# Norm statistics queued some gaps behind their reads, and the softmax denominators copied whole

## The chip, the cores and the metric

The kernel runs on the 8 cores of one Trainium2 chip. Each core takes 4 of the 32 sequences of 2048 tokens and does everything for them; nothing is exchanged between cores. The metric is the device time of the slowest core in microseconds (us), as the median of several executions.

## The reference

One transformer layer on x of 32 x 2048 x 1024, in float32. The parts that matter here:

```
def _layernorm(x):  (x - mean) / sqrt(var + 1e-5)
def _L0_attn_ref(x, ...):
    q, k, v = x @ W + b, as 16 heads of 64
    attn = softmax(q k^T / sqrt(64))
    return (attn @ v) @ Wo + bo
def _L0_ffn_ref(x, ...):
    h = silu(x @ wg^T) * (x @ wu^T)          # 1024 -> 3072, weights dequantized by 1/127
    return h @ wd^T

x = x + layernorm(attn(layernorm(x)))
x = x + layernorm(ffn(layernorm(x)))
```

So there are four norms per token: one ahead of the attention (called LN1 here), one on its output, one ahead of the feed-forward part (LN3), and one on its output (the "final" norm).

## The kernel before

**Tiling.** A core has 8192 tokens, in 16 blocks of 512. The attention of a block goes by 8 pairs of heads; a pair goes by 8 steps, each with two key tiles. The program is one list of instructions per engine, written out by Python, and each engine takes its list strictly from the front: an instruction that waits holds up everything behind it on its engine.

**Phases and gaps.** Phase b runs the attention of block b. One step is `qk_step` (4 score matmuls into PSUM banks 0 to 3, 2 exponentials on ScalarE, L846) and `pv_step` (8 matmuls of values, L867, into bank 4, and 4 of ones, L877, into bank 5, which gives the softmax denominators). Between them lie two "gaps", so that a phase has 128 gaps; a pair ends in gap 14, 30, 46, ... 126. Into the gaps go chunks of 8 matmuls of the other stages: k, v and q projections of a later block (L476, L516), the output projection (L652), the gate and up matmuls of the feed-forward part of block b-1 (L696, gaps 80 to 127 in phases 1 to 11), its down projection (L784), and transposes of normed tiles (L429). In attention phases the chunks have two PSUM banks, 6 and 7, which they take in turn. A bank is free again when its reader has run: for a gate matmul that is `th_t` L708 on VectorE, which waits for the tanh on ScalarE (L705). Phases 2 to 10 are alike; phase 11 has no transposes for LN1 any more; phases 12 to 15 have no projections either. After the last phase come the rest of the output projection and of the feed-forward part.

**Background tasks.** Norms are generators in a list `bg`. `pump(n)` advances one of the first four tasks by a step, n times; it is called once or twice in each gap and once in each gate chunk, between the tanh and L708. A step that yields 0 made nothing, and the next task gets the turn. `ensure(task)` runs a task to its end at once. `tick()` counts `clock["t"]` up once for each chunk or empty gap; `defer(k, fn)` runs fn k ticks later, `flush()` runs all that is deferred at once.

**LN1.** `ln1_task` (L395) reads a tile of 128 tokens with `xin_load` (SyncE's queue, L392), takes statistics with two `bn_stats` (L343, L344) and one `bn_aggr` (L345) on VectorE, lets GpSimd make the reciprocal root (L352, L353) and applies it on VectorE (L371). Four tasks begin in gap 76 of a phase; their transposes lie in gaps 94, 95, 111 and 126. There are two places for tiles, and tile n+2 is read when tile n was applied. `fin_task` (L735) does the final norm: its statistics wait for ScalarE's copies of the down projection (L795).

**End of a pair.** `epilogue` (L888) sums the denominators of the two halves of the partitions: ScalarE copies each half of bank 5 into the other half of `ds_t` (L894, L896), VectorE copies bank 4 into `on_t` (L897) and adds bank 5 and `ds_t` into `dn_t` (L898). `norm` then takes four reciprocals (L906), one in each advance, and the product (L910). The next pair's value matmuls wait for L897, its ones matmuls for L898. `o_chunk` runs all pairs' `norm` to their end before the output projection of a block.

Of the kernel before, what the change touches and what calls it, by code (L numbers as in the profile page):

```python
# [98 lines left out]
def build_program(nseq=NSEQ):  # L99
# [219 lines left out]
    def advance(task):  # L319

        made = next(task["gen"], None)
        if made is None:
            task["done"] = True
            bg.remove(task)
        return made != 0

    def ensure(task):
        while not task["done"]:
            assert advance(task), "a task waits for a tile that is still held"


    st_i = {"n": 0}
# [42 lines left out]
    s_xin = [q.sem("s_xin%d" % i) for i in range(6)]  # L375
    xin_free = [None] * 6
    xin_tok = {}
    ln1_res = {}

    NX0 = 6  # L380
# [6 lines left out]
    def xin_load(n):  # L387
        if n >= 4 * nblk:
            return
        sl, xs = xin_place(n)  # L390
        row = 128 * n
        xin_tok[n] = q.dma(lambda e: e.dma_start(out=xs, in_=X[row:row + 128, :]), s_xin[sl],  # L392
                           [xin_free[sl]])

    def ln1_task(blk, t4):  # L395
        n = 4 * blk + t4
        while t4 >= 2 and not ln1_tasks[blk][t4 - 2]["done"]:
            yield 0
        sl, xs = xin_place(n)
        if n not in xin_tok:  # L400
            flush()
        k, t = stats(xs, [xin_tok[n]])
        t = rstd(k, t, 1.0)
        yield 1
        while lnb_slot(1) is None or (t4 > 0 and not ln1_tasks[blk][t4 - 1]["done"]):
            yield 0
        lsl = lnb_slot(1)
        t = apply_ln(k, t, xs, lsl)
        xin_free[sl] = t
        st_free[k] = t  # L410
        ln1_res[(blk, t4)] = (lsl, t)
        if n + NX0 < 16:
            defer(1, lambda: xin_load(n + NX0))
        elif n >= 16:
            defer(2, lambda: xin_load(n + 2))
        elif n >= 14:
            defer(2, lambda: xin_load(16 + n % 2))
# [147 lines left out]
    def of_take(who):  # L565

        sl = of_n["n"] % 3
        of_n["n"] += 1
        while of_busy[sl]:
            assert advance(of_task[sl]), "a norm cannot go on"  # L570
        of_busy[sl] = True
        of_slot[who] = sl

# [161 lines left out]
    def fin_task(blk, t4):  # L735
        n = 4 * blk + t4
        sl = n % 2
        fsl = of_slot[("f", blk, t4)]
        ft = of_ap(("f", blk, t4))
        xs = xf[:, sl * D:(sl + 1) * D]  # L740
        row = 128 * n
        k, t = stats(ft, f_tok[(blk, t4)])
        t = rstd(k, t, QSC * QSC)
        r4 = rs[:, 2 * k:2 * k + 1]
        r = rstd_of(k)
        m = mean_of(k)
        mr = mrk[:, n % 16:n % 16 + 1]
        t = q.pool(lambda e: e.tensor_scalar(r4, r, QSC, None, ALU.mult), [t])
        tm = q.pool(lambda e: e.tensor_tensor(m, m, r4, ALU.mult), [t])
        tm = q.pool(lambda e: e.tensor_tensor(m, m, mr, ALU.add), [tm, mrk_tok[(blk, t4)]])  # L750
        yield 1
        t = q.dve(lambda e: e.scalar_tensor_tensor(xs, ft, r4, xs, ALU.mult, ALU.add),
                  [t, xf_tok[(blk, t4)]])
        of_free[fsl] = t
        of_busy[fsl] = False
        yield 1
        t = q.dve(lambda e: e.tensor_scalar(xs, xs, m, None, ALU.subtract), [t, tm])
        st_free[k] = t

        def store():  # L760
            xf_free[sl] = q.dma(lambda e: e.dma_start(out=OUT[row:row + 128, :], in_=xs),
                                s_out[sl], [t])
        defer(2, store)
# [124 lines left out]
    def epilogue(P, tp):  # L888
        blk, pr = P // NPAIR, P % NPAIR
        if pr > 0:  # L890
            ensure(norm_tasks[blk][pr - 1])
        elif blk > 0:
            ensure(norm_tasks[blk - 1][7])
        q.act(lambda e: e.activation(ds_t[0:64, :], ps[64:128, 2560:3072], AF.Copy),  # L894
              [tp, on_free[0]])
        ta = q.act(lambda e: e.activation(ds_t[64:128, :], ps[0:64, 2560:3072], AF.Copy))  # L896
        to = q.dve(lambda e: e.tensor_copy(on_t, bank(4)), [tp, on_free[0]])  # L897
        tb = q.dve(lambda e: e.tensor_tensor(dn_t, bank(5), ds_t, ALU.add), [ta])  # L898
        pv_free["a"] = [to]
        pv_free["b"] = [tb]  # L900

        def norm():
            yield 1
            for c in range(4):
                d = dn_t[:, c * 128:(c + 1) * 128]
                t = q.dve(lambda e, d=d: e.reciprocal(d, d), [to, tb])  # L906
                yield 1
            while blk - 1 not in o_done:
                yield 0
            t = q.dve(lambda e: e.tensor_tensor(  # L910
                attn_t[:, pr * 512:(pr + 1) * 512], on_t, dn_t, ALU.mult), [t] + attn_free)
            on_free[0] = t
            attn_tok.setdefault(blk, []).append(t)
        norm_tasks.setdefault(blk, []).append(start_task(norm()))
# [196 lines left out]
    for c in post:  # L1111
        tick()
        pump(1)
        c.go()
    while bg:
        pump(1)
    flush()
    q.put("sync", lambda e: e.nop(), [xf_free[0], xf_free[1]])
# [54 lines left out]
```

How the kernel before makes its waits and increments, by code:

```python
            def body(eng):  # L73
                held = {}
                for fn, toks, sem, amt in steps:
                    for s, v in toks:
                        if held.get(s.name, 0) < v:
                            eng.wait_ge(s.handle, v)
                            held[s.name] = v
                    inst = fn(eng)
                    if sem is not None:
                        inst.then_inc(sem.handle, amt)
```

## Time and profile before

| | us |
|---|---|
| median of 3 executions | 4784.07 |
| the profiled execution | 4784.27 |
| its span on the slowest core (core 6) | 4782.7 |
| spans of all 8 cores | 4759.9 to 4782.7 |
| TensorE (PE) busy with matmuls on core 6 | 4462.7 |
| VectorE (DVE) busy | 2104.5 |
| ScalarE (ACT) busy | 2610.5 |

The span is the time from the first to the last instruction of a core. A row of the profile names an engine, a line of the kernel as L and its number, what is written and read, and often, in brackets or behind a bar, how long the engine was idle just before and what ended that.

### The profile page before, as it was taken

How to read it: one execution, taken by the hardware profiler on the slowest of the kernel's cores; microseconds unless marked ns; L12 is line 12 of the kernel's file. 1: busy time of each engine (PE TensorE's matmuls, PEld its weight loads, DVE VectorE, ACT ScalarE, POOL GpSimd, SP SyncE). 2: the span in 40 equal slices, each digit the busy share in tenths (PEclk: the TensorE clock that was granted, in tenths of full speed). 3: DMA queues.
4: the chain of work that ended last, by engine and by line, in shares of the span. 5: the costliest groups of instructions: out<-in, count | busy, mean ns of one | idle time of the engine just before them, and what ended most of it. 6: DMA issues, size and time to landing. Idle time of an engine off the chain costs nothing.

```text
span 4782.7 us, 83991 instructions; the slowest of 8 cores (4759.9 to 4782.7 us)
## 1 busy us (share of the span) xinstructions
PE 4462.7 (93%) x30720; PEld 1661.7 (35%) x30720; DVE 2104.5 (44%) x3115; ACT 2610.5 (55%) x3097; POOL 349.6 (7%) x828
## 2 busy tenths in 40 slices
PE   6887899999999999999999999999999999999999
PEld 3322233333333333333333333333333333333334
DVE  3334345453453534435344453444535454545453
ACT  1365655556565565655556555565555656565621
POOL 1001001010010100101000010000101010101010
PEclk9998999999999999999999999999999999999999
DMA  7478844444454353544435444453443343434332
GB/s 170 125 163 200 199 147 154 159 147 154 134 174 150 133 175 123 179 145 146 163 122 191 140 147 156 145 164 132 154 159 140 127 147 125 150 123 151 121 126 103
DMA packets 296400, 712.77 MB, mean 149 GB/s; under 512 B 93568, under 2 KB 142720, under 8 KB 295552
## 3 DMA queue, kind: packets, MB, share of 16 engines
q1 hardware_dynamic: 291360, 679.59, 42.8%
q0 software_dynamic: 4640, 27.79, 3.8%
q8 instruction: 257, 4.21, 0.4%
q14 instruction: 143, 1.17, 0.1%
HBM read 611.33 MB, written 138.41 MB: 157 GB/s over the span
## 4 chain that ended last, share of the span: by engine, by line
PE 82%; DMA 6%; DVE 5%; ACT 4%; issue 3%; SPq 1%; POOL 0%; DVEq 0%; ACTq 0%; POOLq 0%
PE ps L696 27%; PE ps L784 13%; PE ps L841 10%; PE ps L867 10%; PE ps L476 8%; PE ps L652 5%; PE ps L516 4%; PE ps L877 4%; DMA xin<-x 3%; ACT e_t L846 3%; DMA xr<-x 1%; DVE bst L343 1%; DVE bst L344 1%; DVE th_t L708 1%; DMA v_d<-vst 1%
## 5 line engine op out<-in xcount | busy, mean ns | idle before, releaser
L846 ACT ACTIVATE e_t<-ps 128x1024 bf16<-128x1024 f32 x2048 | 1974.8, 1023 | 1038.8 <-PE ps L841 1038.8
L696 PE MATMUL ps<-ln_t,ring 128*128 128x512 bf16 x6144 | 1442.7, 387 | 129.3 <-DVE th_t L708 107.6
L696 PEld LDWEIGHTS ps<-ln_t,ring 128*128 128x128 bf16 x6144 | 573.7, 99 | 960.4 <-issue 361.3
L784 PE MATMUL ps<-wd_t,h_t 128*128 128x512 bf16 x3072 | 703.3, 380 | 7.8 <-DVE h_t L714 6.5
L841 PE MATMUL ps<-kv_t 64*128 64x512 bf16 x4096 | 640.4, 384 | 62.8 <-ACT e_t L846 56.0
L867 PE MATMUL ps<-e_t,kv_t 128*32 128x512 bf16 x8192 | 633.9, 386 | 25.6 <-DVE on_t L897 25.6
L708 DVE SCALAR_TENSOR_TENSOR th_t<-th_t,ps 128x512 f32<-128x512 f32 x384 | 259.2, 675 | 797.4 <-ACT th_t L705 797.2
L705 ACT ACTIVATE th_t<-ps 128x512 f32<-128x512 f32 x384 | 229.3, 597 | 457.1 <-PE ps L696 454.8
L906 DVE RECIPROCAL dn_t<-dn_t 128x128 f32<-128x128 f32 x512 | 461.5, 927 | 6.6
L784 PEld LDWEIGHTS ps<-wd_t,h_t 128*128 128x128 bf16 x3072 | 283.0, 98 | 409.3 <-issue 97.4
L877 PE MATMUL ps<-e_t,ones 128*32 128x512 bf16 x4096 | 400.2, 380 | 1.4 <-DVE dn_t L898 1.4
L352 POOL TENSOR_SCALAR rs<-mv 128x1 f32<-128x1 f32 x256 | 68.1, 266 | 4072.2 <-DVE mv L345 4071.9
L714 DVE SCALAR_TENSOR_TENSOR h_t<-th_t,ps 128x512 bf16<-128x512 f32 x384 | 260.4, 678 | 224.1 <-PE ps L696 222.8
L476 PE MATMUL ps<-ln_t,ring 128*128 128x512 bf16 x1408 | 329.0, 380 | 0.2 <-DVE ln_t L439 0.2
L841 PEld LDWEIGHTS ps<-kv_t 64*128 64x128 bf16 x4096 | 128.1, 94 | 505.0 <-issue 500.1
L867 PEld LDWEIGHTS ps<-e_t,kv_t 128*32 128x32 bf16 x8192 | 124.4, 94 | 448.1 <-issue 448.1
L652 PE MATMUL ps<-ring,attn_t 128*128 128x512 bf16 x1024 | 239.8, 386 | 8.1 <-DVE attn_t L910 8.1
L897 DVE COPY on_t<-ps 128x512 f32<-128x512 f32 x128 | 88.3, 690 | 313.0 <-PE ps L877 313.0
L795 ACT ACTIVATE of_t<-ps 128x512 f32<-128x512 f32 x128 | 76.5, 597 | 267.0 <-PE ps L784 256.5
L343 DVE BATCH_NORM_STATS2 bst<-of_t 128x6 f32<-128x512 f32 x128 | 87.2, 681 | 269.7 <-ACT of_t L795 269.4
L476 PEld LDWEIGHTS ps<-ln_t,ring 128*128 128x128 bf16 x1408 | 126.4, 98 | 188.2 <-issue 56.2
L526 DVE TENSOR_TENSOR vst<-ps,bvb 128x512 bf16<-128x512 f32 x128 | 87.3, 684 | 234.6 <-PE ps L516 191.6
(63 smaller groups left out, 2514.5 us busy)
## 6 DMA issues: line engine op xcount, KB each, us to landing
ring<-wgu_bf SPq DMA_DIRECT2D x384, 512.0 KB, 3.7
kv_t<-k_d SPq DMA_DIRECT2D x128, 512.0 KB, 4.1
kv_t<-v_d SPq DMA_DIRECT2D x128, 512.0 KB, 6.0
xr<-x SPq DMA_DIRECT2D x70, 512.0 KB, 6.5
ring<-wo_bf SPq DMA_DIRECT2D x64, 512.0 KB, 3.3
x_d<-xr SPq DMA_DIRECT2D x64, 512.0 KB, 4.2
xf<-x_d SPq DMA_DIRECT2D x64, 512.0 KB, 5.3
out<-xf SPq DMA_DIRECT2D x64, 512.0 KB, 3.0
```

What stands on the lines that cost most here:

```text
L476: tp = q.pe(lambda e, o0=o0, di=di: e.matmul(bank(b), w[:, o0:o0 + 128], fm[:, di * 512:(di + 1) * 512], start=(di == 0), stop=(di == 7)), ...
L652: tp = q.pe(lambda e, w=w, d0=d0, di=di: e.matmul(bank(b), attn_t[:, di * 512 + t4 * 128:di * 512 + (t4 + 1) * 128], w[:, d0:d0 + 512], st ...
L696: tp = q.pe(lambda e, o0=o0, di=di: e.matmul(bank(b), w[:, o0:o0 + 128], ln3_t[:, di * 512:(di + 1) * 512], start=(di == 0), stop=(di == 7 ...
L705: tt = q.act(lambda e: e.activation(th, bank(b), AF.Tanh, scale=0.5 * QSC), [tp, th_free[sl]])
L708: t1 = q.dve(lambda e: e.scalar_tensor_tensor(th, th, 1.0, bank(b), ALU.add, ALU.mult), [tt])
L714: te = q.dve(lambda e: e.scalar_tensor_tensor(dst, th, 0.5 * QSC * QSC, bank(b), ALU.mult, ALU.mult), [tp, gate["t1"]] + h_gate + h_free)
L784: tp = q.pe(lambda e, hc=hc: e.matmul(bank(b), h_t[:, hc * 512 + t4 * 128:hc * 512 + (t4 + 1) * 128], wd_t[:, hc * D + n * 512:hc * D + (n ...
L841: tp = q.pe(lambda e, lo=lo, hi=hi, kt=kt, j=j, hd=hd: e.matmul(bank(2 * j + hd), kv_t[lo:hi, base + kt * 128:base + (kt + 1) * 128], kv_t ...
L846: te = q.act(lambda e, j=j, sl=sl: e.activation(e_t[:, sl * 1024:(sl + 1) * 1024], ps[:, 1024 * j:1024 * (j + 1)], AF.Exp, scale=0.125), [ ...
L867: q.pe(lambda e, hd=hd, sl=sl, kt=kt, va=va, p0=p0: e.matmul(ps[p0:p0 + 32, 2048:2560], kv_t[:, va:va + 32], e_t[:, sl * 1024 + hd * 512:s ...
L877: tp = q.pe(lambda e, hd=hd, sl=sl, p0=p0: e.matmul(ps[p0:p0 + 32, 2560:3072], ones, e_t[:, sl * 1024 + hd * 512:sl * 1024 + (hd + 1) * 51 ...
L906: t = q.dve(lambda e, d=d: e.reciprocal(d, d), [to, tb])
```

## The change

Four things, of which the first carries the others:

- `until(tick_no)` yields 0 until the clock has reached a tick, unless something is being run to its end by `ensure` or `of_take` (then `rush` is above 0).
- `ln1_task` waits up to 3 ticks for its read to have been issued instead of flushing at once, and from tile 16 on until 5 ticks after that read's issue before its statistics are queued.
- `fin_task` queues its statistics 2 ticks after its first advance.
- `epilogue` has one copy on ScalarE, of the whole bank 5 into `ds_t`, and this frees the bank. The swap of the halves is done later, in `norm`, by two ScalarE copies out of `ds_t` into `dn_t`; two ticks later VectorE adds `ds_t` to it in place.

```
+    def until(tick_no):
+        while clock["t"] < tick_no and not rush[0]:
+            yield 0
...
     def xin_load(n):
+        xin_due[n] = clock["t"] + (5 if n >= 16 else 0)
...
     def ln1_task(blk, t4):
         if n not in xin_tok:
+            yield from until(clock["t"] + 3)
+        if n not in xin_tok:
             flush()
+        yield from until(xin_due[n])
         k, t = stats(xs, [xin_tok[n]])
...
     def fin_task(blk, t4):
+        yield from until(clock["t"] + 2)
         k, t = stats(ft, f_tok[(blk, t4)])
...
     def epilogue(P, tp):
-        q.act(lambda e: e.activation(ds_t[0:64, :], ps[64:128, 2560:3072], AF.Copy),
-              [tp, on_free[0]])
-        ta = q.act(lambda e: e.activation(ds_t[64:128, :], ps[0:64, 2560:3072], AF.Copy))
+        td = q.act(lambda e: e.activation(ds_t, bank(5), AF.Copy), [tp, on_free[0]])
         to = q.dve(lambda e: e.tensor_copy(on_t, bank(4)), [tp, on_free[0]])
-        tb = q.dve(lambda e: e.tensor_tensor(dn_t, bank(5), ds_t, ALU.add), [ta])
         pv_free["a"] = [to]
-        pv_free["b"] = [tb]
+        pv_free["b"] = [td]
         def norm():
+            yield 1
+            q.act(lambda e: e.activation(dn_t[0:64, :], ds_t[64:128, :], AF.Copy),
+                  [td, on_free[0]])
+            ta = q.act(lambda e: e.activation(dn_t[64:128, :], ds_t[0:64, :], AF.Copy))
+            yield from until(clock["t"] + 2)
+            tb = q.dve(lambda e: e.tensor_tensor(dn_t, dn_t, ds_t, ALU.add), [ta])
             yield 1
             for c in range(4):
                 d = dn_t[:, c * 128:(c + 1) * 128]
```

`ensure` and `of_take` count `rush` up and down around their loops, and the loop that empties `bg` at the very end calls `tick()` too.

## Rows read from the trace of the kernel before

**Rows 1.** The page, engines: busy us, share of the span, instructions.
```profile
PE 4462.7 (93%) x30720; PEld 1661.7 (35%) x30720; DVE 2104.5 (44%) x3115; ACT 2610.5 (55%) x3097; POOL 349.6 (7%) x828
```
**Rows 2.** Waits of PE, whole span: us in total, times, longest us.
```profile
PE ps L696 <- DVE th_t L708: 107.6, 40, 7.6
PE ps L841 <- ACT e_t L846: 56.0, 119, 0.9
```
**Rows 3.** Stretches: phases 2 to 10; phase 11 (length, then busy us by engine, clock).
```profile
707.60:3339.30 2631.70, 2501.47 (x17286) 929.06 (x17288) 1169.67 (x1729) 1485.53 (x1765) 179.65 (x432) 0.99 0.46 151
3339.30:3613.70 274.40, 272.30 (x1890) 100.61 (x1888) 119.48 (x174) 161.32 (x193) 16.14 (x40) 1.00 0.45 152
```
**Rows 4.** Waits of PE in phases 2 to 10, 707.6 to 3339.3.
```profile
PE ps L696 <- DVE th_t L708: 94.5, 36, 5.1
PE ps L429 <- DVE th_t L708: 11.5, 9, 1.3
PE ps L867 <- DVE on_t L897: 9.8, 9, 2.1
```
**Rows 5.** Timeline, phase 7, gaps 78 to 83: start us, us, engine, what [idle before].
```profile
2324.53 0.37 SPq L392 DMA_DIRECT2D xin<-x  x1
...
2332.63 0.69 DVE L343 BATCH_NORM_STATS2 bst<-xin 128x6 f32<-128x512 f32 x1 [7.01 <-DMA xin<-x]
...
2336.54 6.23 PE L696 MATMUL ps<-ln_t,ring 128*128 128x512 bf16 x16 [4.60 <-DVE th_t L708]
```
**Rows 6.** Timeline, phase 7, an undisturbed gate chunk and the pair's end in gap 94.
```profile
2363.44 3.63 PE L696 MATMUL ps<-ln_t,ring 128*128 128x512 bf16 x16
2365.50 0.60 ACT L705 ACTIVATE th_t<-ps 128x512 f32<-128x512 f32 x1 [0.92 <-PE ps L696]
...
2368.30 1.90 PE L696 MATMUL ps<-ln_t,ring 128*128 128x512 bf16 x8
...
2370.69 0.60 ACT L705 ACTIVATE th_t<-ps 128x512 f32<-128x512 f32 x1
2370.77 0.69 DVE L898 TENSOR_TENSOR dn_t<-ps,ds_t 128x512 f32<-128x512 f32 x1 [1.59 <-ACT ds_t L896]
...
2372.44 0.63 DVE L708 SCALAR_TENSOR_TENSOR th_t<-th_t,ps 128x512 f32<-128x512 f32 x1
...
2373.21 1.89 PE L696 MATMUL ps<-ln_t,ring 128*128 128x512 bf16 x8 [2.56 <-DVE th_t L708]
```
**Rows 7.** Stretches behind two stalls of PE: length, PE busy, ..., clock, DMA.
```profile
2748.70:2751.50 2.80, 2.80 (x8) 0.88 (x6) 0.58 (x1) 0.00 (x0) 0.00 (x0) 0.51 0.16 66
2383.90:2387.30 3.40, 3.40 (x16) 1.41 (x16) 3.40 (x6) 0.60 (x1) 0.27 (x1) 1.00 0.11 45
```
**Rows 8.** Groups by form: busy us, mean ns of one | idle before.
```profile
L894 ACT ACTIVATE ds_t<-ps 64x512 f32<-64x512 f32 x128 | 76.1, 594 | 4.5 <-PE ps L877 1.4
L910 DVE TENSOR_TENSOR attn_t<-on_t,dn_t 128x512 bf16<-128x512 f32 x128 | 88.2, 689 | 10.3 <-DVE dn_t L906 0.5
L429 PE MATMUL ps<-ident,lnb 128*128 128x128 bf16 x1024 | 81.3, 224 | 44.5 <-DVE lnb L371 31.8 <-DVE th_t L708 12.8
```
**Rows 9.** Waits of PE in phases 12 to 15, 3613.7 to 4571.2.
```profile
PE ps L696 <- DVE ln_t L439: 20.1, 4, 5.0
PE ps L784 <- DVE h_t L714: 5.5, 4, 1.4
```
**Rows 10.** Timeline, phase 12, around the first gate matmul.
```profile
3707.18 0.69 DVE L897 COPY on_t<-ps 128x512 f32<-128x512 f32 x1 [10.76 <-PE ps L877]
...
3712.58 3.57 PE L696 MATMUL ps<-ln_t,ring 128*128 128x512 bf16 x8 [5.04 <-DVE ln_t L439]
```
**Rows 11.** Timeline, phase 7, the final norm's addition just ahead of the pair's end.
```profile
2238.03 1.28 DVE L752 SCALAR_TENSOR_TENSOR xf<-of_t,rs,xf 128x1024 f32<-128x1024 f32 x1 [1.61 <-POOL rs L748]
```
**Rows 12.** Waits of PE in phase 0, 203.4 to 422.
```profile
PE ps L841 <- ACT e_t L846: 23.9, 52, 0.9
PE ps L867 <- DVE on_t L897: 5.5, 1, 5.5
```

More of the change, by code:

```diff
@@ L325, in advance @@
         return made != 0
+    rush = [0]
     def ensure(task):
+        rush[0] += 1
         while not task["done"]:
             assert advance(task), "a task waits for a tile that is still held"
+        rush[0] -= 1
+    def until(tick_no):
+        while clock["t"] < tick_no and not rush[0]:
+            yield 0
     st_i = {"n": 0}
@@ L377, in build_program @@
     xin_tok = {}
+    xin_due = {}
     ln1_res = {}
@@ L568, in of_take @@
         of_n["n"] += 1
+        rush[0] += 1
         while of_busy[sl]:
             assert advance(of_task[sl]), "a norm cannot go on"
+        rush[0] -= 1
         of_busy[sl] = True
@@ L1115, in build_program @@
     while bg:
+        tick()
         pump(1)
```

## The prediction

> **What bounds the kernel now.** I read the stretches by phase first. In phase 11, 274.4 us long, PE is busy for 272.3 and its clock is whole: there is nothing left to win [rows 3]. The nine phases before it take 2631.7, that is 292.4 each, 18.0 more. Phase 11 lacks four transposes per phase; a transpose of eight matmuls costs 81.3 / 128 = 0.64 [rows 8], four 2.5. The other 15.5 are stalls and a lowered clock: PE is idle for (2631.7 - 2501.5) / 9 = 14.5 per phase against 2.1 in phase 11, and busy for 277.9 against 272.3 + 2.5, so 3.1 per phase go to matmuls at half clock. So PE sets the end, and what holds it up is to be found one wait at a time.
>
> The waits of PE say who holds it: in phases 2 to 10 nearly all is VectorE, `th_t` L708 with 94.5 us in 36 waits, and in 9 waits each 11.5 ahead of a transpose and 9.8 for `on_t` [rows 4]. VectorE is not short of time (1169.7 busy of 2631.7 [rows 3]); it stands still in front of something. The timeline shows two patterns, each twice per phase. In the first, the statistics of a tile of x stand at the head of VectorE's queue for 7.01 us because the read was issued only 8.1 us before they start; L708 is behind them, and PE idles 4.60 [rows 5]. In the second, at a pair's end, `dn_t` L898 waits 1.59 for ScalarE's second half copy, a reciprocal goes ahead as well, and L708 starts at 2372.44; as a transpose took the other of the two banks, PE idles 2.56 [rows 6]. Eighteen waits of the second kind make 46.1; the other 48.4 of the 94.5 are the first kind.
>
> The clock: behind a stall of 2.56 it was 0.51 (half, 1.2 instead of 2.4 GHz), behind one of 2.15 it stayed at 1.00 [rows 7]. Behind the 4.60, sixteen matmuls took 6.23 [rows 5]; undisturbed ones take 3.63 [rows 6]. So a long stall is paid nearly one and a half times.
>
> **Part 1, LN1's statistics.** Nothing is removed; three VectorE instructions, and the GpSimd pair that follows them, enter their queues five ticks behind the read. Five gaps are 5 x 292.4 / 128 = 11.4 us, against the 8.1 from issue to arrival [rows 5]. The read itself also enters SyncE's queue up to two ticks later than with the flush; the ticks count from there, so the cover moves along. What waits for these statistics is a transpose 10 or more gaps on, some 23 us. So I cost the move at nothing and take all 48.4, and 8.0 of the 13.1 that the phases before hold (107.6 - 94.5 [rows 2, 4]; the other 5.1 are two stalls of the second kind): 56.4. If the cover were short by 3 us, a stall of that size would come back; that is a rival below. In phase 0 one stall of 5.5 has the same cause [rows 12]: 5.5.
>
> **Part 2, the denominators.** At the pair's end ScalarE has one copy instead of two ahead of the tanh, and VectorE's addition and first reciprocal move out of L708's way. An undisturbed tanh starts 2.06 behind its matmuls' start (2365.50 - 2363.44); here that gives 2370.36 instead of 2370.69, and the single copy is over by then. Then 0.60 of tanh, 0.08 to the next engine, 0.69 of L708 and 0.1 to PE: PE goes on at about 2371.81 instead of 2373.21 [rows 6]. That saves 1.40 of 2.56; the remaining 1.16 is the tanh's own length and stays. Twenty of these (phases 1 to 10): 28.0. Where the transpose and not the up matmul waits, the stall is 1.3 at most, and 1.4 earlier it is gone: 11.5 [rows 4]. Together 39.5.
>
> What it adds: the whole copy has 128x512 like the tanh, 0.60 [rows 6]. The two copies out of SBUF are nowhere in the trace; a copy out of PSUM of that shape is 594 ns [rows 8]. From both sides: below, nothing where ScalarE is idle anyway (55% busy [rows 1]); above, all of the difference, three copies for two, 0.6 for each pair, where ScalarE paces PE. I take nothing in phases 1 to 15, where a step of two filled gaps lasts 4.9 (2368.30 - 2363.44) and ScalarE needs two exponentials of 1.0, a tanh and the copies, 4.4 at a pair's end; and in phase 0, where PE waits for the exponentials 52 times [rows 12], one copy more for each of 8 pairs: -4.8. The addition out of SBUF costs what L910 costs, 0.69 [rows 8], as now. It has a new wait, for the two copies; behind it on VectorE stand a reciprocal and the next L708, but two ticks, 4.6 us, lie between against 1.2 of copies. The copies themselves wait for nothing new, as the whole copy ran just ahead of them; behind them on ScalarE stand a transpose's copy or the next exponentials. Behind a pair's end that has no filler, at the start of phase 1 and after phase 15, the chain to the output projection is longer: +0.6 for the copy, and about 1.9 where the copies also stand behind a tanh: -2.5.
>
> The Trainium skill speaks against this part: ScalarE: Activation LUTs, section Rules for kernel authors, gives simple arithmetic to VectorE, which it calls up to three times faster per element in bf16. For this copy out of PSUM in float32 the trace says otherwise: 128x512 takes 0.60 on ScalarE [rows 6] and 0.69 on VectorE [rows 10]. By the rule the copies would go to VectorE, which would give the 4.8 of phase 0 back and change nothing else in the sum.
>
> **Part 3, the clock.** The stalls of over 2.5 us in phases 2 to 10 shrink to 1.2 or vanish, and those of up to 2.15 had no dip behind them. So the 3.1 per phase worked out above come back: 9 x 3.1 = 28.
>
> **Part 4, phases 12 to 15.** Four times the first gate matmul waits 5.04 for the copy of the last transpose, 20.1 in all [rows 9]. VectorE had `on_t` from 3707.18 to 3707.87, then the addition and the final norm's statistics ahead of that copy [rows 10]; both leave. The transpose ended at 3712.58 - 5.04 = 3707.54; with the copy right behind `on_t`, and as long, PE goes on at about 3708.7, a stall of 1.2: 4 x 3.85 = 15.4. The eight matmuls behind it took 3.57 instead of 1.90 [rows 10, 6]; with what follows I put the clock at 2 each, 8. The four waits for `h_t`, 5.5 [rows 9], come from the addition and the reciprocal ahead of L708 at a pair's end, and go. Together 29.
>
> **Part 5, the final norm's statistics.** In phases 2 to 10, 9.8 are lost because `on_t` stands behind a final norm that itself waits 1.61 for GpSimd [rows 4, 11]. Two ticks later its three VectorE and five GpSimd instructions are behind `on_t`, but another norm can slide ahead of another pair's end. Bounds 0 and 9.8; I take 5.
>
> **The sum.** 56.4 + 5.5 + 39.5 + 28 + 29 + 5 - 4.8 - 2.5 = 156.1. From the span 4782.7: 4626.6; with the 1.6 that the profiled execution (4784.27) has around its span, 4628. The median (4784.07) is 0.2 from that execution, so 4628 stands for the median too: 3.3% less.
>
> **The rivals.**
> - *The reads are what is late.* If the reads land over 11.4 us behind their issue once PE runs faster, or a norm is run to its end before its time, the statistics stall as now. For it: the whole wait moves with the queue of SyncE. Against: 11.4 leaves 3.3 of cover over the 8.1. Then 56.4 and some 20 of the clock are not won: 4704.
> - *The bank stall stays.* If the tanh, not VectorE, decides in gap 94, because the whole copy waits behind the exponentials as the half copies did, 39.5 and the rest of the clock, 9, fall away: 4677.
> - *ScalarE becomes the bound, and the kernel slower.* Each pair has 0.6 more on ScalarE, and two copies of 0.59 now sit between chunks and ahead of the next exponentials. If every pair's scores waited for all of it, 128 x 1.8 = 230, and 4628 + 230 = 4858. It decides from (4784 - 4628) / 128 = 1.2 per pair on. For it: PE does wait for exponentials 119 times. Against: these waits are at most 0.9 and 56.0 in all [rows 2], and ScalarE is idle 45% of the time.
> - *Nothing left over.* If the remaining 20 x 1.16, the 4.7 of part 4, the rest of part 5, and the costs vanish as well, and the start of phase 0 gains some 10: 4628 - 50 = 4578.
>
> **How the numbers follow.** A chance of 0.62 for the forecast, 0.10 for late reads, 0.10 for the bank stall, 0.08 for ScalarE, 0.10 for the last. The forecast's own range is 4600 to 4660. For 8 in 10 the range must take in the bank stall and reach to the edge of late reads, and down towards the last case: 4585 to 4705. About 2% (4688) is what a measurement here can tell from no change. The forecast, the last case and most of the bank stall lie below it: 0.78; late reads and a mild ScalarE case within: 0.17; slower by over 2%, a ScalarE bound with dips of the clock on top: 0.05.
>
> **What would show it.** Part 1: no statistics of x waiting on a read from phase 1 on. Part 2: at gap 94 and 126 stalls of about 1.2 instead of 2.56, none ahead of the transpose in gap 111. Clock: whole from phase 2 to 15. Part 4: the waits for `ln_t` near 5 in all. Wrong would be: waits of PE for the exponentials that have grown well beyond 56, or phases 2 to 10 over 285 each.

## The result and the profile after

The changed kernel takes 4641 to 4643 us against 4781 to 4784: a ratio of 0.9702, with a 95% interval of 0.9678 to 0.9726, so 3.0% less, where 3.3% was forecast. In some executions, the profiled one of the changed kernel among them (4698.96 us), the cores of a die have a lower granted clock and take longer, so all times given are of executions without that, and all rows and spans are of cores without it. The rows of the changed kernel are of core 6, the core that is shown of before: its span of 4632.2 us stands against 4782.7. Core 6 was the slowest core before and is not after; so it fell by 150.5, while the time of the kernel fell by 140 (4782.3 to 4642.1, medians).

The stretches of the changed kernel come first. The columns are the stretch, its length, the busy time and instructions of PE, PEld, DVE, ACT and POOL, the granted clock, the DMA share and GB/s. In order: the start, phase 0, phase 1, phases 2 to 10, phase 11, phases 12 to 15, and the rest.

```profile
0.00:198.90 198.90, 156.65 (x776) 73.07 (x776) 78.98 (x133) 36.78 (x44) 25.22 (x56) 0.96 0.61 150
198.90:411.90 213.00, 173.09 (x1414) 59.35 (x1416) 68.26 (x96) 149.44 (x174) 15.59 (x33) 0.95 0.76 180
411.90:681.80 269.90, 237.86 (x1730) 86.63 (x1728) 115.83 (x173) 166.52 (x200) 20.86 (x47) 0.97 0.72 188
681.80:3194.20 2512.40, 2469.10 (x17282) 922.49 (x17280) 1165.93 (x1729) 1528.68 (x1837) 166.77 (x432) 1.00 0.47 159
3194.20:3468.00 273.80, 272.13 (x1890) 100.61 (x1888) 121.02 (x176) 166.06 (x201) 15.07 (x40) 1.00 0.46 152
3468.00:4419.90 951.90, 928.00 (x6762) 327.39 (x6760) 458.23 (x670) 612.34 (x730) 61.57 (x160) 0.99 0.40 136
4419.90:4632.20 212.30, 190.32 (x884) 85.67 (x880) 95.43 (x142) 26.34 (x44) 25.91 (x60) 0.95 0.33 117
```

Against before, stage by stage (core 6, us; the forecast column is the prediction's sum sorted by stage):

| stage | before | after | change | forecast |
|---|---|---|---|---|
| start and phase 0 | 422.0 | 411.9 | -10.1 | -0.7 |
| phase 1 | 285.6 | 269.9 | -15.7 | -10.2 |
| phases 2 to 10 | 2631.7 | 2512.4 | -119.3 | -118.1 |
| phase 11 | 274.4 | 273.8 | -0.6 | 0 |
| phases 12 to 15 | 957.5 | 951.9 | -5.6 | -29.0 |
| rest | 211.5 | 212.3 | +0.8 | +1.9 |
| span | 4782.7 | 4632.2 | -150.5 | -156.1 |

The nine long phases came out within 1 us each of the forecast. That it is so close is in part luck: core 6 has the longest such stretch before, on the other seven cores it takes 2611.6 to 2625.6, against 2511.3 to 2513.0 on cores 4 to 7 after, a gain of about 110. On core 6 PE gained in both ways: its idle time went from 2631.7 - 2501.5 = 130.2 [rows 3] to 2512.4 - 2469.1 = 43.3, which is 86.9 less (forecast 90.1), and its busy time fell from 2501.5 to 2469.1, 32.4 less (forecast 28), because the granted clock is 1.00 for the whole stretch. One stage missed by far: phases 12 to 15 gave 5.6 of 29. That the total on core 6 is within 6 of the forecast is luck again: these 23.4 are balanced by 17.8 that came unforeseen in other stages.

PE's waits in phases 2 to 10 of the changed kernel (total, times, longest):

```profile
PE ps L712 <- DVE th_t L724: 22.9, 18, 1.5
PE ps L858 <- ACT e_t L863: 12.4, 27, 0.5
PE ps L884 <- DVE on_t L912: 5.7, 8, 1.2
PE ps L443 <- DVE th_t L724: 0.3, 1, 0.3
```

These answer to [rows 4]: `th_t` fell from 36 waits of 94.5 to 18 of 22.9, the waits ahead of a transpose from 11.5 to 0.3, and `on_t` from 9.8 to 5.7 (on the eight cores of before it was 5.7 to 9.8). The 18 that are left are those of gaps 94 and 126, 1.27 each on average. And from phase 1 to the end one row is all that VectorE's statistics of x still wait for a read on core 6, one wait in phase 1 (on core 4 it is one of 4.7):

```profile
DVE bst L352 <- DMA xin<-x: 0.7, 1, 0.7
```

The timeline of gap 94 of phase 7 answers to the second half of [rows 6] (start, length, engine, what; in brackets the idle time before it and its releaser):

```profile
2271.48 0.60 ACT L911 ACTIVATE ds_t<-ps 128x512 f32<-128x512 f32 x1
2272.51 0.60 ACT L721 ACTIVATE th_t<-ps 128x512 f32<-128x512 f32 x1 [0.43 <-PE ps L712]
2273.14 0.63 ACT L918 ACTIVATE dn_t<-ds_t 64x512 f32<-64x512 f32 x1
2273.21 0.69 DVE L724 SCALAR_TENSOR_TENSOR th_t<-th_t,ps 128x512 f32<-128x512 f32 x1 [1.87 <-ACT th_t L721]
2273.79 0.63 ACT L920 ACTIVATE dn_t<-ds_t 64x512 f32<-64x512 f32 x1
2274.05 1.89 PE L712 MATMUL ps<-ln_t,ring 128*128 128x512 bf16 x8 [1.24 <-DVE th_t L724]
...
2277.44 0.69 DVE L922 TENSOR_TENSOR dn_t<-dn_t,ds_t 128x512 f32<-128x512 f32 x1
```

Read it downward: ScalarE waits 0.43 for the matmuls before the tanh, so the whole copy is out of the tanh's way; L724 follows the tanh at once; PE goes on after 1.24 instead of 2.56. The two swapped halves pass while L724 runs, and the addition comes 3 us after the second one has ended.

### The profile page after: what moved, and what is told of

The parts are those of the page before. It is cut to its first block, busy times and chain, and to the rows that moved or that the text cites. A ratio compares the mean times of both kernels' runs of the same rounds, so it can differ in the third digit from the quotient of the medians.

```text
span 4697.4 us, 83621 instructions; the slowest of 8 cores (4628.1 to 4697.4 us)
## 1 busy us (share of the span) xinstructions
PE 4422.7 (94%) x30200; PEld 1667.4 (35%) x30720; DVE 2103.2 (45%) x3115; ACT 2685.5 (57%) x3225; POOL 329.5 (7%) x828
## 4 chain that ended last, share of the span: by engine, by line
PE 85%; DMA 4%; ACT 4%; DVE 3%; issue 3%; SPq 1%; POOL 0%; DVEq 0%; ACTq 0%; POOLq 0%
PE ps L712 29%; PE ps L801 12%; PE ps L858 10%; PE ps L884 10%; PE ps L490 8%; PE ps L668 5%; PE ps L530 4%; PE ps L894 4%; ACT e_t L863 3%; DMA xr<-x 1%; DMA q_d<-kst 1%; DVE dn_t L926 1%; DMA xin<-x 1%; PE ps L443 1%; DVE bst L352 0%
## 5 line engine op out<-in xcount | busy, mean ns | idle before, releaser
L712 PE MATMUL ps<-ln_t,ring 128*128 128x512 bf16 x5914 | 1401.2, 387 | 64.7 <-DVE th_t L724 29.1
L724 DVE SCALAR_TENSOR_TENSOR th_t<-th_t,ps 128x512 f32<-128x512 f32 x384 | 263.0, 685 | 936.7 <-ACT th_t L721 936.6
L926 DVE RECIPROCAL dn_t<-dn_t 128x128 f32<-128x128 f32 x512 | 447.0, 916 | 5.4 <-DVE dn_t L922 0.5
L801 PEld LDWEIGHTS ps<-wd_t,h_t 128*128 128x128 bf16 x3072 | 287.5, 99 | 422.0 <-issue 156.1
L361 POOL TENSOR_SCALAR rs<-mv 128x1 f32<-128x1 f32 x256 | 54.8, 214 | 4004.9 <-DVE mv L354 4004.5
L490 PE MATMUL ps<-ln_t,ring 128*128 128x512 bf16 x1320 | 315.2, 380 | 9.6 <-issue 7.5
L682 DVE TENSOR_TENSOR of_t<-ps,bob 128x512 f32<-128x512 f32 x128 | 87.8, 686 | 366.5 <-PE ps L668 366.2
```

What stands on the lines that cost most here:

```text
L490: tp = q.pe(lambda e, o0=o0, di=di: e.matmul(bank(b), w[:, o0:o0 + 128], fm[:, di * 512:(di + 1) * 512], start=(di == 0), stop=(di == 7)), ...
L712: tp = q.pe(lambda e, o0=o0, di=di: e.matmul(bank(b), w[:, o0:o0 + 128], ln3_t[:, di * 512:(di + 1) * 512], start=(di == 0), stop=(di == 7 ...
L724: t1 = q.dve(lambda e: e.scalar_tensor_tensor(th, th, 1.0, bank(b), ALU.add, ALU.mult), [tt])
L801: tp = q.pe(lambda e, hc=hc: e.matmul(bank(b), h_t[:, hc * 512 + t4 * 128:hc * 512 + (t4 + 1) * 128], wd_t[:, hc * D + n * 512:hc * D + (n ...
```

## The experiments

**Each of the three parts alone.** The theory: nearly all comes from the statistics of x and from the denominators' bank. The rival: one of them does it all, or the clock comes back only with both. Three kernels are the kernel before with `until`, the counting of `rush`, the tick at the tail and one part of the diff.

```diff
 # x_only: of the diff, only
+        xin_due[n] = clock["t"] + (5 if n >= 16 else 0)
...
+            yield from until(clock["t"] + 3)
...
+        yield from until(xin_due[n])
         k, t = stats(xs, [xin_tok[n]])
```

> Only LN1's statistics are held back (ticks after the read); the end of a pair and the final norm are as before. Theory (the parts add up, each through its own stalls of PE): no statistics wait for a read of x from phase 1 on, the eighteen stalls of 4.2 and 1.1 us in phases 2 to 10 are gone, the eighteen of 2.56 us at the ends of pairs and the nine of 1.28 ahead of a transpose are all still there; 56 + 6 + some 25 of half clock less than before, 4695. Rival (the statistics only trade places: they stand in front of another L708): waits of PE for th_t stay above 80 us in phases 2 to 10, 4740 or more.

Measured: 4719 to 4724, a ratio of 0.9835 (0.9786 to 0.9884). In phases 2 to 10 of core 4 of it (the stretch, then PE's waits there; then the 3.4 us that follow one stall, at half clock):

```profile
701.00:3274.60 2573.60, 2496.58 (x17282) 928.60 (x17280) 1172.90 (x1729) 1484.90 (x1765) 178.96 (x432) 0.99 0.47 155
PE ps L712 <- DVE th_t L724: 46.3, 18, 2.8
PE ps L443 <- DVE th_t L724: 11.8, 9, 1.6
```

```profile
2699.10:2702.50 3.40, 3.40 (x12) 0.89 (x9) 0.68 (x2) 0.00 (x0) 0.00 (x0) 0.50 0.13 54
```

All of the read stalls are gone (94.5 - 46.3 = 48.2, forecast 48.4), and nothing else: the bank stalls and the transposes wait as before. But PE's busy time fell only from 2501.5 to 2496.6. The eighteen stalls of 2.56 that are left keep the clock down: behind 16 of them it was halved for 3.4 us, as in the row; on core 6 of the kernel before that was so behind 7 of its 18. Over all eight cores it is 12 to 17 of 18 here and 1 to 9 of 18 before, so this is not a matter of the core. The difference lies mostly in gap 94, where each stall stood some 36 us behind a read stall before and at most 3 of 9 were followed by half clock; here it is 6 to 9 of 9. So the expectation was missed on the clock, not on the waits; the time is 26 above the expected 4695.

```diff
 # den_only: of the diff, only norm() and epilogue()
+        td = q.act(lambda e: e.activation(ds_t, bank(5), AF.Copy), [tp, on_free[0]])
...
+            q.act(lambda e: e.activation(dn_t[0:64, :], ds_t[64:128, :], AF.Copy),
+                  [td, on_free[0]])
+            ta = q.act(lambda e: e.activation(dn_t[64:128, :], ds_t[0:64, :], AF.Copy))
+            yield from until(clock["t"] + 2)
+            tb = q.dve(lambda e: e.tensor_tensor(dn_t, dn_t, ds_t, ALU.add), [ta])
```

> Only the end of a pair is changed (whole copy, swap out of SBUF, late addition); all statistics are queued as before. Theory: the 2.56 us stalls become 1.2 to 1.3, those of 1.28 vanish, the stalls behind reads of x stay at 4.2 and 1.1; in phases 12 to 15 the wait for ln_t shrinks from 5.0 to about 3 and that for h_t goes; 40 + 6 + 8 + some 12 of half clock less, about 4715. The new wait for on_t of 3 to 4 us in phases 12 to 15 is not here. Rival (the longer chain of the end of a pair, one more step in the list of tasks, pushes an output norm ahead of on_t): that wait is here too.

Measured: 4698.6 in one execution, some 16 under the expectation. Phases 2 to 10 take 2556.9 on the core shown, core 5, and phases 12 to 15 942.2. Its waits of PE in phases 2 to 10, then in phases 12 to 15:

```profile
PE ps L707 <- DVE th_t L719: 56.8, 36, 3.8
```

```profile
PE ps L707 <- DVE ln_t L448: 11.0, 4, 3.0
```

36 waits are still there. With 18 bank stalls of 1.27 (22.9) the read stalls make 33.9, and no longer 48.4. The timelines show why. In phase 7 of before, two reciprocals of the pair that ended in gap 78 stand between the late statistics and L708 (first row, which lies behind the statistics of [rows 5]). With the addition two ticks later they stand behind L719, and PE waits 1.87 there:

```profile
2334.14 1.71 DVE L906 RECIPROCAL dn_t<-dn_t 128x128 f32<-128x128 f32 x2
```

```profile
2290.44 0.69 DVE L352 BATCH_NORM_STATS2 bst<-xin 128x6 f32<-128x512 f32 x1 [8.45 <-DMA xin<-x]
...
2291.96 0.67 DVE L719 SCALAR_TENSOR_TENSOR th_t<-th_t,ps 128x512 f32<-128x512 f32 x1
...
2292.77 5.30 PE L707 MATMUL ps<-ln_t,ring 128*128 128x512 bf16 x16 [1.87 <-DVE th_t L719]
```

Nine times 1.71 is 15.4, about the 14.5 that are gone. PE's busy time is 2480.0 there, so the clock gave 21.5 back. Late, the copy of the last transpose waits 3.0 instead of 5.04, since the addition has left and the final norm's statistics have not.

The two parts save 58.1 and 74.8 in phases 2 to 10 on these cores, each without the other; the whole change saves 119.3. They overlap by 13.6 rather than needing each other, and these two reciprocals, which either part takes out of PE's wait, are about that much.

```diff
 # fin_only: of the diff, only
+        yield from until(clock["t"] + 2)
         k, t = stats(ft, f_tok[(blk, t4)])
```

> Only the final norm's statistics are held back two ticks. Theory: the waits for on_t in phases 2 to 10 (9.8 us) shrink by half or more, but in phases 12 to 15 the output norm slides ahead of on_t and PE waits 3 to 4 us for it four times, with half clock behind; ln_t there shrinks from 5.0 to 3.5; in sum within 10 us of before, 4775 to 4790. Rival (the wait for on_t comes from the longer chain of the end of a pair): no wait for on_t in phases 12 to 15, 4760.

Measured: 4764 to 4784, a ratio of 0.995 (0.9913 to 0.9988), so at most a small gain. On core 7 the first row is of phases 2 to 10, the others are of phases 12 to 15, whose length is as before (957.8):

```profile
PE ps L879 <- DVE on_t L909: 3.8, 2, 2.6
```

```profile
PE ps L707 <- DVE ln_t L448: 14.2, 4, 3.5
PE ps L879 <- DVE on_t L909: 6.4, 4, 1.9
```

In phases 2 to 10 the ticks do what they were meant to: two waits for `on_t` are left of nine. Late, the last transpose's copy won 20.1 - 14.2 = 5.9, but a row has come that [rows 9] does not have: the value matmuls wait for `on_t`, up to 1.9 where 3 to 4 were expected.

**The final norm's ticks taken out of the changed kernel.** The late phases had missed the forecast by 23, and the ticks of part 5 were the first suspect. This is the changed kernel without fin_only's one line.

> The changed kernel without the two ticks ahead of the final norm's statistics. Theory (these two ticks make the wait for on_t in phases 12 to 15): that wait, 14 us in four, is gone with its half clock, the wait for ln_t there rises from 1.2 to about 3, the waits for on_t in phases 2 to 10 come back to about 10; 5 to 15 us less than the changed kernel, 4630. Rival (the longer chain makes it): the four waits of 3 to 4 us stay and the kernel is 10 us slower than the changed one, 4652.

Measured: 4637.7 in one execution. Phases 2 to 10 take 2512.0 on the cores of it, as in the changed kernel, with the same 22.9 of `th_t`; phases 12 to 15 take 940.8 on the core shown instead of 951.9, and their only wait for VectorE of note is

```profile
PE ps L712 <- DVE ln_t L453: 11.0, 4, 3.0
```

So in the changed kernel the two ticks win nothing where they were meant to (phases 2 to 10; `on_t` waits 5.7 with them and without) and cost some 11 us late, of which 4 show in the time of the kernel: they save 11.0 - 4.7 at the transpose's copy, and pay 14.1 for `on_t` and the lowered clock behind it. The rows of that are in the next section.

**Is ScalarE free?** The change adds a copy per pair to ScalarE. If ScalarE paces nothing, more copies cost nothing. The kernel is the changed one, with the two swapping copies done twice (into an unused tile of bf16), +1.26 us per pair.

```diff
+    dx_t = sb("dx_t", [128, 512], BF16)
+    dx_tok = [None]
...
             ta = q.act(lambda e: e.activation(dn_t[64:128, :], ds_t[0:64, :], AF.Copy))
+            q.act(lambda e: e.activation(dx_t[0:64, :], ds_t[64:128, :], AF.Copy), [dx_tok[0]])
+            dx_tok[0] = q.act(lambda e: e.activation(dx_t[64:128, :], ds_t[0:64, :], AF.Copy))
+            ta = dx_tok[0]
```

> The changed kernel with the two swap copies done twice (the second time into a scratch tile that nothing reads), and VectorE's addition waiting for the last of the four: another 1.26 us on ScalarE for each of the 128 pairs, twice what the change added. Theory (ScalarE has room at the ends of pairs): phases 2 to 15 stay within 5 us of the changed kernel's, only the start may lose some 10; 4642 to 4655. Rival (ScalarE paces PE, and the gain was cut by what it was given): up to 128 x 1.26 = 161 more, 4700 to 4800, with waits of PE for the exponentials that have doubled.

Measured: 4688.7 in one execution, 46 more than the changed kernel, for 128 x 1.26 = 161 of added work. Phases 2 to 10, and PE's waits there (some 280 records of matmuls are missing in this stretch, so its PE busy time is too low):

```profile
695.20:3228.20 2533.00, 2435.12 (x16998) 923.74 (x17288) 1167.29 (x1730) 1614.83 (x1981) 166.13 (x432) 1.00 0.48 157
PE ps L860 <- ACT e_t L865: 21.6, 54, 0.6
PE ps L445 <- ACT ln_t L453: 8.8, 9, 1.0
```

It lies between the two ranges, 34 above the theory's and 11 below the rival's, so the theory is missed. ScalarE is no bound, but it is not free either, though it is busy for only 1528.7 of 2512.4 us in that stretch of the changed kernel: 20.6 us more in 72 pairs, 0.29 for 1.26 of work (over the whole kernel 0.36). What the added copy of the change itself costs is not this rate: the waits for `e_t` of the changed kernel from phase 0 to the end are

```profile
PE ps L858 <- ACT e_t L863: 55.2, 114, 2.0
```

against 56.0 in 119 waits before [rows 2], so as far as these waits tell the first 0.6 were nearly free, and the next 1.26 were not.

**How late is late enough?** The diff holds the statistics 5 ticks behind the read. If the cover of 11.4 against 8.1 is what matters, 2 ticks (4.6 us) must bring waits on the read back.

```diff
-        xin_due[n] = clock["t"] + (5 if n >= 16 else 0)
+        xin_due[n] = clock["t"] + (2 if n >= 16 else 0)
```

> The changed kernel with 2 ticks instead of 5 between a read of x and its statistics: 4.6 us of cover instead of 11.4. Theory (the cover has to outlast the read, 8.1 us from issue to landing in the trace of before): statistics wait for reads again, up to 3.5 us, and PE stalls some 2 us once per phase in phases 1 to 10, no more clock lost; 15 to 25 us more than the changed kernel, 4662. Rival (what held VectorE up was only the flush that put read and statistics back to back, any distance does): no wait of PE, 4642.

On cores 4 to 7 the spans are 4652 to 4663, against 4628 to 4638 of the changed kernel, some 24 more. VectorE's waits in phases 2 to 10:

```profile
DVE bst L352 <- DMA xin<-x: 9.7, 9, 2.1
```

One of the two reads per phase is late again: the statistics wait for it 1.1 on average and 2.1 at most, where up to 8.1 - 4.6 = 3.5 was worked out. The prediction had read the 8.1 from one read; in phases 2 to 10 of before the first read of a phase lands 6.7 to 8.5 us behind its issue and the second 4.1 to 5.8, so that for the second the short cover is enough. PE lost only some 5 in phases 2 to 10 by it; about 10 were lost in phase 1, where on these four cores the statistics of the first read wait 5.7 to 8.9. That it is late there because more reads are under way (DMA share 0.72 in phase 1 of the changed kernel, 0.47 in phases 2 to 10) is likely, but not shown. The other 9 of the 24 lie in the start and phase 0, where no tile that the edit touches is read yet. So the sum of about 15 is at the lower end of what was expected, and it is not where it was expected.

**The two details of the denominators.** Queueing the swapping copies at once, ahead of the tanh, and leaving out the two ticks before the addition tells what each of these positions is worth.

```diff
 # swap_now: in epilogue(), behind the whole copy, instead of in norm()
         pv_free["b"] = [td]
+        q.act(lambda e: e.activation(dn_t[0:64, :], ds_t[64:128, :], AF.Copy), [td])
+        ta = q.act(lambda e: e.activation(dn_t[64:128, :], ds_t[0:64, :], AF.Copy))
...
 # in norm()
-            q.act(lambda e: e.activation(dn_t[0:64, :], ds_t[64:128, :], AF.Copy),
-                  [td, on_free[0]])
-            ta = q.act(lambda e: e.activation(dn_t[64:128, :], ds_t[0:64, :], AF.Copy))
```

> The changed kernel with the two swap copies queued on ScalarE at once, behind the whole copy and so ahead of the tanh; VectorE's addition stays late. Theory (what ScalarE has ahead of the tanh at a pair's end counts one for one): the tanh starts about 1.0 later, the twenty stalls of 1.24 become 2.2, the nine ahead of a transpose come back at some 0.9; 25 to 30 us more than the changed kernel, 4670. Rival (only VectorE's addition and reciprocal ahead of L708 mattered): 1.24 as in the changed kernel, 4642.

```diff
 # add_now: in norm()
-            yield from until(clock["t"] + 2)
             tb = q.dve(lambda e: e.tensor_tensor(dn_t, dn_t, ds_t, ALU.add), [ta])
```

> The changed kernel without the two ticks between the swap copies and the addition, which so stands on VectorE ahead of the pair's first L708 and waits for copies that ScalarE does behind the tanh. Theory (the addition's wait holds up L708): L708 starts 1.3 of copies and 0.7 of addition later than in the changed kernel, the twenty stalls become about 3.2 with half clock behind many, those ahead of a transpose come back at 2; 20 x 2 + 9 x 2 + some 25 of clock, 80 more, 4720. Rival (L708 has that much time): 4642 to 4655.

Measured: 4684 to 4688 for the first (0.9795, 0.9753 to 0.9837), 4765.9 in one execution of the second. PE's waits in phases 2 to 10, of the first (core 5) and then of the second (core 6):

```profile
PE ps L712 <- DVE th_t L724: 40.2, 18, 2.5
PE ps L443 <- DVE th_t L724: 8.3, 9, 0.9
```

```profile
PE ps L712 <- DVE th_t L724: 57.2, 18, 3.4
PE ps L443 <- DVE th_t L724: 16.8, 9, 1.9
```

The stalls came out as worked out, 40.2 / 18 = 2.23 (expected 2.2) and 57.2 / 18 = 3.18 (expected 3.2), the transposes at 0.9 and 1.9 (expected 0.9 and 2). The times are each further up than expected, by 16 and 46. The clock goes down again behind these stalls: phases 2 to 10 are longer than in the changed kernel by 40.5 and 79.5, of which the growth of the waits for `th_t` makes 25.3 and 50.8. The addition's position is worth most: without its two ticks it stands on VectorE in front of L724, waiting for copies that stand behind the tanh, and the bank stall is longer than before the change, 3.18 against 2.56. So it is not the whole copy that shortens the stall, but that copy with both the swap and the addition moved behind L724.

**The remaining 1.27, and a faster version.** The prediction held that 1.16 per bank stall would stay, as the tanh's and L724's own length. It stays because the transpose of that gap stands between the gate matmuls and the up matmuls and takes the bank. Put ahead of the gate matmuls, the transpose no longer does so.

```diff
         if 5 <= nt1 < nblk:
             lay(t1_list(nt1), 88, ngap)
+            for g in (94, 126):
+                place[g] = place[g][-1:] + place[g][:-1]
```

> The changed kernel with the transpose ahead of the gate matmuls in gaps 94 and 126, not behind them. Theory (what is left of the stall at the ends of pairs, 1.24 us, is the tanh and L708 behind the gate matmuls when only a transpose lies between them and the next matmuls on the same bank): with the gate matmuls' 1.9 us between, ScalarE's copy of the transpose is done in time, all twenty stalls vanish, 25 us less: 4617. Rival (the stall is the start of the next phase's or pair's order and moves with the bank): waits for th_t stay, or turn into waits for ScalarE's copy of the transpose of 1 us each, 4640.

Measured: 4625 to 4629, a ratio of 0.9665 (0.9623 to 0.9706), which is 14 less than the changed kernel where 25 was expected; phases 2 to 10 of core 6 alone gave 21. In place of the 22.9 there is, in phases 2 to 10, the first row; the second is of phases 12 to 15, where all is as it was:

```profile
PE ps L712 <- ACT ln_t L451: 6.0, 18, 0.3
```

```profile
PE ps L884 <- DVE on_t L912: 15.1, 4, 4.6
```

With the ticks of part 5 left only where they help, for the last two tiles of each phase:

```diff
+        if t4 >= 2:
             yield from until(clock["t"] + 2)
         k, t = stats(ft, f_tok[(blk, t4)])
```

> As the run with the transpose first, and the final norm's statistics are held back two ticks only for the last two tiles of a block. Theory (holding back the first two pushes the fourth output norm ahead of on_t in phases 12 to 15; holding back the third takes its statistics out of the way of ln_t): no wait for on_t of 3 to 4 us and none for ln_t over 1.3 in phases 12 to 15, these four phases at 930 to 937 instead of 950; 4617 - 17 = 4600. Rival (any held-back norm costs the same pump elsewhere): phases 12 to 15 stay at 945 or more.

Measured: 4600.1 and 4600.7, a ratio of 0.9608 (0.9567 to 0.965): this beats both kernels, the changed one by 41. Phases 2 to 10 and 12 to 15 of it (the first again with some 280 records of matmuls missing), and the only wait of PE for the late phases' transposes:

```profile
682.50:3171.40 2488.90, 2430.36 (x16998) 920.73 (x17288) 1168.11 (x1729) 1525.96 (x1837) 180.27 (x432) 1.00 0.50 160
3444.90:4374.70 929.80, 905.49 (x6639) 325.22 (x6760) 457.65 (x670) 611.86 (x730) 65.82 (x160) 1.00 0.42 139
```

```profile
PE ps L712 <- ACT ds_t L912: 4.7, 4, 1.2
```

No wait for `on_t` is left late, and the clock is whole from phase 2 to 15. The late phases are 929.8, that is 27.7 under before's 957.5: what the prediction had promised of them, 29, was there to be had.

## Why the prediction was right, and where it was not

The step that failed is part 4, phases 12 to 15: the sum has 29 there, and 5.6 came. It took the final norm's delay as a pure gain in these phases, and what was delayed made a new wait of 14.1 and kept the clock down. The other parts in turn:

**Part 1, the statistics of x: right.** x_only took 48.2 of 48.4 away, and from phase 2 on the "late reads" did not come. In phase 1 one did: the statistics of its first read wait 0.7 on core 6 of the changed kernel, 4.7 on its core 4 and 6.0 on core 4 of x_only, where the read landed 12.2 us behind its issue. So the cover of 3.3 us was enough for nine phases and not for phase 1, and due2 shows that a shortage costs less than the late-reads rival had it.

**Part 2, the denominators: right in the mechanism, and nearly in size.** 2.56 became 1.27 where 1.16 was worked out (L724 starts 0.10 behind the tanh's end, not 0.08; PE follows 0.15 behind L724, not 0.1). The transposes' 11.5 went to 0.3. The rival in which the bank stall stays is refuted by the timeline above. No run puts the copies on VectorE, the other way that the prediction speaks of; what it would have given back in phase 0 was small anyway. The ScalarE price of phase 0, 4.8, was too high: PE's waits for the exponentials from the start to the end of phase 0 went from 24.5 to 25.3 us, 0.8 more, while the 5.5 for `on_t` [rows 12] went. The longer chain at a phase without filler was too low: `attn_t` waits 3.9 + 4.2 before and 6.6 + 5.9 after, at the start of phase 1 and behind phase 15, 4.4 more, and `on_t` at the start of phase 1 takes 1.3 more; 2.5 was taken. A further 4.5 of gain in the start was not foreseen; it is no more than the difference between cores (the first exponentials begin at 197.0 to 202.1 us on the eight cores of before), so it is not to be put down to an edit. The 5.5 by which phase 1 beat its forecast are mostly clock: PE's busy time there fell by 4.4 (242.3 to 237.9), and the sum had counted the clock in phases 2 to 10 alone.

**Part 3, the clock: right as a sum, wrong as to whose it is.** 32.4 came back where 28 was taken. The prediction had it leave with any stall that is cut. x_only shows that the bank stalls alone hold nearly the whole of it down (4.9 came back with the read stalls gone), and den_only that 21.5 come back with the read stalls still there. Its rule that stalls of up to 2.15 have no dip behind them, read from one stall, does not hold: in den_only the 16 matmuls behind the stall of 1.87 took 5.30 instead of 3.63 (rows above).

**Part 4, phases 12 to 15: this is the step that failed.** It promised 29, by "the addition and the final norm's statistics" leaving the place ahead of the last transpose's copy. They did leave, and both waits shrank as worked out: `ln_t` from 20.1 to the second row below, and `h_t`'s 5.5 are gone. (The second row names ScalarE's copy, which ended 0.01 us before PE went on; the transpose's copy ended 0.25 before, as in [rows 10], and is what PE waited for.) PE's waits in phases 12 to 15 of the changed kernel:

```profile
PE ps L884 <- DVE on_t L912: 14.1, 4, 4.0
PE ps L712 <- ACT ds_t L911: 4.7, 4, 1.2
PE ps L858 <- ACT e_t L863: 4.1, 8, 0.5
```

The first row is new. What was put off in one gap comes up in another. And the 8 of clock did not come back: PE's busy time rose from 925.8 to 928.0, since half clock now follows the new stalls (27 us in all) as it had followed those for `ln_t` (20). The row of these phases before:

```profile
3613.70:4571.20 957.50, 925.80 (x6762) 326.67 (x6760) 456.11 (x670) 594.59 (x699) 67.86 (x160) 0.99 0.39 134
```

So the 5.6 are, but for rounding, 15.4 won for `ln_t`, 5.5 for `h_t` and 1.9 for `e_t`, less 14.1 for `on_t`, 1.0 for new short waits for `th_t` and 2.2 of PE's busy time. The timeline of phase 12 at the end of its second pair:

```profile
3533.92 0.69 DVE L352 BATCH_NORM_STATS2 bst<-of_t 128x6 f32<-128x512 f32 x1
3534.52 0.68 DVE L353 BATCH_NORM_STATS2 bst<-of_t 128x6 f32<-128x512 f32 x1
...
3536.73 1.28 DVE L628 SCALAR_TENSOR_TENSOR xr<-of_t,rs,xr 128x1024 f32<-128x1024 f32 x1 [1.22 <-POOL rs L362]
3538.12 0.69 DVE L352 BATCH_NORM_STATS2 bst<-xr 128x6 f32<-128x512 f32 x1
...
3539.64 0.66 DVE L912 COPY on_t<-ps 128x512 f32<-128x512 f32 x1
3540.45 1.05 PE L884 MATMUL ps<-e_t,kv_t 128*32 128x512 bf16 x8 [3.77 <-DVE on_t L912]
```

The same place before:

```profile
3675.34 0.69 DVE L343 BATCH_NORM_STATS2 bst<-of_t 128x6 f32<-128x512 f32 x1
...
3682.37 0.68 DVE L897 COPY on_t<-ps 128x512 f32<-128x512 f32 x1
```

The pair's last matmuls ended at 3532.6, and ScalarE copied its denominators at 3533.53. On VectorE an output norm stands ahead of `on_t`: two statistics, 1.22 of standing still for GpSimd, the addition and two more statistics. `on_t` comes at 3539.64, and PE idles 3.77, four times 14.1, and its eight matmuls then take 1.05 where other such rows show 0.61 or 0.62: half clock. The first tiles' final norms, held two ticks, had pushed this norm backwards by a few us, into the pair's end: it begins 1.3 us behind the pair's last matmuls. Before, the same norm began 4.4 us ahead of their end (3679.7) and cost PE nothing. The prediction's part 5 had the sentence for it ("another norm can slide ahead of another pair's end") but priced only phases 2 to 10, where its 5 were about right in number (4.1) and not by their cause: no_fin, den_only and x_only show 5.7 of `on_t` there without the ticks on the cores shown, and so does core 1 of the kernel before. The sum of the late phases should have carried the same warning as a term of its own. That the ticks are the cause is shown by three runs: no_fin, without them, and fin2_tfirst, without them for the first two tiles of a block, have no wait for `on_t` there, and fin_only, with them alone, has one. It is smaller there (6.4 against 14.1), and den_only has none, so the longer chain of the denominators makes it worse but does not make it.

**The rivals.** ScalarE as the bound is refuted (55.2 of waits against 56.0), but more_act shows that its headroom is small. "Nothing left over", 4578, did not come by this change, but two further moves reach 4600. What was said to show the prediction wrong, phases of over 285 or grown waits for `e_t`, did not appear; phases 2 to 10 take 279.2 each, 279.3 were forecast. Of the signs for it two came only in part: the clock is whole from phase 2 to 11 and not to 15 (0.99), and one read is waited for in phase 1. The waits for `ln_t` near 5 came (4.7).

## What to carry to other kernels

In an in-order queue, an instruction that waits charges its wait to everything behind it, so look in the timeline for an engine that stands still while the one you care about waits for it, and move the waiting instruction back by the longest wait that its rows show and not more. Each instruction that is moved back lands in front of something else: follow it to the next deadline of its queue, in every stage of the program, and add that as a term of its own, since the delay that helps one stage can cost another. A late step can have two places, and one that is moved alone (the copies without the addition) can make the stall longer than it was.

## What the runs showed of the hardware

The length of a stall does not settle by itself what the clock does. Behind stalls of 2.56 the clock was halved (1.2 instead of 2.4 GHz) 7 times in 18 on core 6 of the kernel before (1 to 9 on its eight cores) and 16 times in 18 on core 4 of x_only (12 to 17), and behind 7 to 9 of swap_now's 18, most of which are 2.20 long, where the prediction had leaned on one stall of 2.15 without it [rows 7]. Behind the changed kernel's stalls of 1.24 to 1.5 in gaps 94 and 126 it never fell in phases 2 to 10 on cores 4 to 7. So the clock that one group of stalls costs could not be read off the kernel before: with the read stalls gone, the bank stalls that were left had it behind them more often.

A ScalarE copy of 64x512 in float32 took 0.63 us out of SBUF (256 of them), against 0.59 out of PSUM [rows 8]: the price that the prediction lacked. The Trainium skill, ScalarE: Activation LUTs, section What ACT_TABLE_LOAD costs, gives an instruction with immediate scale and bias 186 ns and 0.833 ns per element, which for 512 would be an estimate of 0.61; that section makes no difference by the source, and the rows lie 0.02 on either side of it.
